# Dividing VectorE's long 16-bit operations in a counting sort on Trainium2

### What is the reference?

```python
# x: 12500 x 256; src, dst, edge_weight: 200000 edges
h = layernorm(x) @ weight
x = x + segment_sum(edge_weight[:, None] * h[dst], src, 12500) + b     # rows = src, cols = dst
xn = layernorm(x) * gamma + beta
w_full = softmax over the top 2 of 8 of (xn @ Wr + br), spread over the 8 experts
x = x + sum over e of w_full[:, e] * (gelu(xn @ W1[e] + b1[e]) @ W2[e] + b2[e])
```

### What was edited?

Each of the long operations is written as several over neighbouring groups of the same tiles: the one-hot of the bins in five parts (of its 14 groups), each product and the halving in two, each comparison with `hi` in three, each value product in two. The semaphore of the operation is raised by the last part. `lohot` and the smaller folds stay whole.

```diff
--- before.py
+++ after.py
@@ -61,6 +61,14 @@
 PARTS_W = 6
 PIECES = 4
 PTILES = CHUNK // PIECES
+
+
+def parts(n, count):
+
+    return [slice(n * k // count, n * (k + 1) // count) for k in range(count)]
+
+
+HOT_PARTS, FOLD_PARTS, HI_PARTS, VAL_PARTS = 5, 2, 3, 2
 CROWS = 32
 assert CHUNK * P + BINS * (RUN - 1) <= HI * LO and NCH <= CROWS
 MAXRUNS = (COLS * P + BINS * NCH * (RUN - 1)) // RUN
@@ -1229,10 +1237,14 @@
             dve.wait_ge(s_numbers, 1)
 
             def one_hot(j, to):
-                cols = bins16[:, bass.ds(CHUNK * j, CHUNK)].rearrange("p (g c) -> p g c", c=GRP)\
-                    .unsqueeze(2).broadcast_to([P, GRPS, BINS, GRP])
-                v.tensor_tensor(to, numbers[:, :, :].unsqueeze(1).broadcast_to([P, GRPS, BINS, GRP]), cols,
-                                ALU.is_equal).then_inc(s_hot, 1)
+
+                for g in parts(GRPS, HOT_PARTS):
+                    n = g.stop - g.start
+                    cols = bins16[:, bass.ds(CHUNK * j + g.start * GRP, n * GRP)].rearrange("p (g c) -> p g c", c=GRP)\
+                        .unsqueeze(2).broadcast_to([P, n, BINS, GRP])
+                    last = v.tensor_tensor(to[:, g], numbers[:, :, :].unsqueeze(1).broadcast_to([P, n, BINS, GRP]), cols,
+                                           ALU.is_equal)
+                last.then_inc(s_hot, 1)
 
             def bins_of(q):
                 cols = slice(q * QCOLS, (q + 1) * QCOLS)
@@ -1378,11 +1390,18 @@
 
                 h = GRPS // 2
                 dve.wait_ge(s_evac, GRPS * j + h)
-                v.tensor_tensor(place[:, 0:h], place[:, 0:h], hot[:, 0:h], ALU.mult).then_inc(s_sort, 1)
+                for g in parts(h, FOLD_PARTS):
+                    last = v.tensor_tensor(place[:, g], place[:, g], hot[:, g], ALU.mult)
+                last.then_inc(s_sort, 1)
                 dve.wait_ge(s_evac, GRPS * j + GRPS)
-                step("prod_b", v.tensor_tensor(place[:, h:GRPS], place[:, h:GRPS], hot[:, h:GRPS], ALU.mult))
+                for g in parts(h, FOLD_PARTS):
+                    g = slice(h + g.start, h + g.stop)
+                    last = v.tensor_tensor(place[:, g], place[:, g], hot[:, g], ALU.mult)
+                step("prod_b", last)
                 n = BINS // 2
-                step("half", v.tensor_tensor(fold[:, :, :, :], place[:, :, 0:n, :], place[:, :, n:2 * n, :], ALU.add))
+                for g in parts(GRPS, FOLD_PARTS):
+                    last = v.tensor_tensor(fold[:, g], place[:, g, 0:n, :], place[:, g, n:2 * n, :], ALU.add)
+                step("half", last)
                 if more:
                     chunk_hot(j + 1)
                 if scale:
@@ -1399,11 +1418,11 @@
 
                 def against(n, hot_ap, values):
 
-                    v.tensor_tensor(hot_ap, steps16[:, 0:2 * n].rearrange("p (n c) -> p n c", c=2).unsqueeze(1)
+                    return v.tensor_tensor(hot_ap, steps16[:, 0:2 * n].rearrange("p (n c) -> p n c", c=2).unsqueeze(1)
                                     .broadcast_to([P, hot_ap.shape[1], n, 2]),
-                                    values.unsqueeze(2).broadcast_to([P, hot_ap.shape[1], n, 2]), ALU.is_equal).then_inc(s_sort, 1)
-
-                against(LO // 2, lohot[:, :, :].rearrange("p t (n c) -> p t n c", c=2), lo2[:, :, :])
+                                    values.unsqueeze(2).broadcast_to([P, hot_ap.shape[1], n, 2]), ALU.is_equal)
+
+                against(LO // 2, lohot[:, :, :].rearrange("p t (n c) -> p t n c", c=2), lo2[:, :, :]).then_inc(s_sort, 1)
                 dve.wait_ge(s_sort, done(SORT, "lohot", j))
                 if b:
                     records(j - 1, 0, None if is_first(i) else i)
@@ -1411,14 +1430,19 @@
                     records(j - 1, 1, None if isinstance(i, int) and i == 1 else i - 1)
                 dve.wait_ge(s_vals2, j + 1)
                 for s in range(PIECES):
-                    t = slice(s * PTILES, (s + 1) * PTILES)
                     if s >= 2 or not (is_first(i) and b == 0):
                         dve.wait_ge(s_moved, PIECES * j + s - 1)
-                    against(HI // 2, hihot[:, s % 2].rearrange("p k (n c) -> p k n c", c=2), hi2[:, t, :])
-                    wide = [P, PTILES, PARTS_W, LO // 2, 2]
-                    v.tensor_tensor(lovals[:, s % 2].rearrange("p k w (n c) -> p k w n c", c=2),
-                                    lohot[:, t, :].rearrange("p t (n c) -> p t n c", c=2).unsqueeze(2).broadcast_to(wide),
-                                    vals2[:, t].unsqueeze(3).broadcast_to(wide), ALU.mult).then_inc(s_sort, 1)
+                    for k in parts(PTILES, HI_PARTS):
+                        t = slice(s * PTILES + k.start, s * PTILES + k.stop)
+                        last = against(HI // 2, hihot[:, s % 2, k].rearrange("p k (n c) -> p k n c", c=2), hi2[:, t, :])
+                    last.then_inc(s_sort, 1)
+                    for k in parts(PTILES, VAL_PARTS):
+                        t = slice(s * PTILES + k.start, s * PTILES + k.stop)
+                        wide = [P, k.stop - k.start, PARTS_W, LO // 2, 2]
+                        last = v.tensor_tensor(lovals[:, s % 2, k].rearrange("p k w (n c) -> p k w n c", c=2),
+                                               lohot[:, t, :].rearrange("p t (n c) -> p t n c", c=2).unsqueeze(2).broadcast_to(wide),
+                                               vals2[:, t].unsqueeze(3).broadcast_to(wide), ALU.mult)
+                    last.then_inc(s_sort, 1)
 
             def node_stats(i):
                 dve.wait_ge(s_xin, 16 * (i + 1) + (16 if is_last(i, BODIES) else 0))
```

### What does the profiler show before the change?

One profiled execution on the slowest core, in us unless ns is written; L12 is line 12 of the kernel. 1 busy time (PEld: TensorE's weight loads), 2 busy tenths in 40 slices (PEclk: granted clock), 3 DMA queues, 4 the chain that ended last, 5 costly groups with the idle time before them and its releaser, 6 DMA issues.

```text
span 4269.3 us, 63761 instructions
## 1 busy us (share of the span) xinstructions
PE 3071.6 (72%) x15672; PEld 1938.7 (45%) x15673; DVE 2845.5 (67%) x6737; ACT 851.9 (20%) x1745; POOL 2867.7 (67%) x2607
## 2 busy tenths in 40 slices
PE   6676777774776776767777677777775444999994
PEld 3354445443333333333333333333433444888984
DVE  8899999994555555555555555555545774777773
ACT  0234443431000000000000000000002663444442
POOL 0077777787777777777777777777772775555553
PEclk9688888886666666776666766767655556999997
DMA  0123111011333333333333333333378433555556
GB/s 27 51 92 108 56 35 35 26 37 41 105 105 103 104 105 104 105 105 102 105 105 107 107 106 106 107 106 106 107 88 181 147 106 110 90 92 90 94 91 162
DMA packets 222959, 401.31 MB, mean 94 GB/s; under 512 B 54167, under 2 KB 155340, under 8 KB 220356
## 3 DMA queue, kind: packets, MB, share of 16 engines
q0 software_dynamic: 137216, 282.92, 28.0%
q1 hardware_dynamic: 78020, 100.02, 7.7%
q10 hardware_dynamic: 7552, 16.78, 1.1%
HBM read 303.88 MB, written 108.73 MB: 97 GB/s over the span
## 4 chain that ended last, share of the span: by engine, by line
PE 48%; DVE 19%; issue 19%; POOL 6%; DMA 3%; DVEq 2%; ACT 0%; SPq 0%; POOLq 0%; ACTq 0%
PE psum L857 32%; PE psum L901 11%; POOL expert_in L659 3%; DVE lovals L1419 2%; POOL rows L644 2%; DVE rows L1402 2%; DVE lohot L1490 2%; PE psum L757 1%; DMA rows<-h_rows,fold 1%; DMA sums<-rows,node_st 1%; DVE hot L1234 1%; DVE fold L1385 1%; DVE place L1381 1%; DVE place L1383 1%; DVE acc L1499 1%
## 5 line engine op out<-in xcount | busy, mean ns | idle before, releaser
L857 PE MATMUL psum<-rows,lohot 128*128 128x256 f32 x3456 | 1598.5, 583 | 610.4 <-DVE lohot L1490 350.8
L644 POOL DMA_INDIRECT rows<-h_rows,fold x1728 | 1659.7, 960 | 550.4 <-issue 465.2
L857 PEld LDWEIGHTS psum<-rows,lohot 128*128 128x128 f32 x3456 | 781.3, 269 | 1406.0 <-DVE lohot L1490 721.8
L1499 DVE TENSOR_TENSOR acc<-acc,psum 128x256 f32 x1728 | 727.9, 421 | 819.5 <-PE psum L857 804.8
L620 POOL DMA_INDIRECT runs_out<-rec_out,addr x448 | 640.6, 1430 | 383.1 <-issue 375.7
L1490 DVE TENSOR_SCALAR lohot<-ramp,fold 128x128 f32<-128x128 f32 x1728 | 618.2, 363 | 168.9 <-issue 162.9
L683 POOL DMA_INDIRECT sums<-rows,node_st x212 | 333.6, 1574 | 297.0 <-DVE rows L1763 216.9
L1107 ACT CAST fold<-psum 128x32 int32<-128x32 f32 x54 | 10.1, 186 | 2096.8 <-PE psum L840 2061.2
L659 POOL DMA_INDIRECT expert_in<-rows,slot_st x196 | 226.5, 1156 | 125.9 <-issue 63.2
L757 PE MATMUL psum<-lovals,rows 128*128 128x192 bf16 x3136 | 288.0, 247 | 30.4 <-DVE lovals L1419 30.3
L901 PE MATMUL psum<-acc,late 128*128 x2544 | 286.5, 273 | 6.5 <-DVE late L1748 6.5
(11 more groups left out here) (248 smaller groups left out, 2800.9 us busy)
## 6 DMA issues: line engine op xcount, KB each, us to landing
rows<-h_rows,fold POOLq DMA_INDIRECT x1728, 2.8
late<-expert_in SPq DMA_DIRECT2D x106, 260.0 KB, 3.0
sums<-acc SPq DMA_DIRECT2D x7, 1792.0 KB, 15.8
out_dram<-sums SPq DMA_DIRECT2D x4, 3125.0 KB, 26.3
acc<-in_x_dram SPq DMA_DIRECT2D x13, 896.0 KB
h_rows<-late SPq DMA_DIRECT2D x42, 256.0 KB
acc<-in_L_ffn_W_dram ACTq DMA_DIRECT2D x16, 512.0 KB, 8.7
weight_pairs<-acc ACTq DMA_DIRECT2D x8, 1024.0 KB, 5.2
```

The source lines that it names most:

```text
L644: pool.indirect_dma_start(out=rows[:, slot_k, :], out_offset=None, in_=h_rows[:, :], in_offset=bass.IndirectOffsetOnAxis(ap=rec_idx[:, b, ...
L857: mm(bank[k % 4][:, 0:D], pick[:, k % 4, :], rows[:, k % PER, :], start=True, stop=True).then_inc(s_sum, 1)
L1499: v.tensor_tensor(at, at, bank[k % 4][:, 0:D], ALU.add).then_inc(s_acc, 1)
```

### How fast was the old version?

| | |
|---|---|
| median of three runs | 4274.35 us |
| the profiled execution | 4271.35 us, span 4269.3 us |
| VectorE (DVE) busy over the span | 2845.5 us, 67% |
| TensorE (PE) busy, mean granted clock | 3071.6 us, 72%; 0.736 |
| GpSimd (POOL) busy | 2867.7 us, 67% |
| VectorE busy, 574 to 632 us (two chunks of the sort) | 55.81 of 58 us |
| GpSimd busy, the same stretch | 46.40 of 58 us |
| a scatter of the sort on GpSimd (L620, x448) | mean 1430 ns |
| histogram one-hot and `hot` (L1234, x56) | 128x5488, mean 3016 ns |
| products and halving (L1381, L1383, L1385, x28 each) | 128x2744, mean 1569, 1583, 1588 ns |
| comparison with `hi` (L1402, x112) | 128x3584, mean 2022 ns |
| value products (L1419, x112) | 128x2688, mean 1553 ns |

### What was expected?

VectorE was taken to bound the histogram and sort. 644 added instructions at 0.07 us cost 45 us, less 9 us of GpSimd lag and 4 us of TensorE waits: 32 us more, 4306 us, range 4280 to 4332 us.

### Did it help?

The kernel now needs 0.78% more time.

The changed kernel takes 4306.16 us (median of four runs, 4303.31 to 4310.27 us); before, run beside it, takes 4274.38 us (4266.06 to 4277.47 us). The ratio is 1.0078, with a 95% interval from 1.0061 to 1.0096; the medians differ by 31.8 us, slower. The profiled execution took 4303.31 us, with a span of 4301.6 us and a mean granted clock of 0.738 (before 0.736).

What follows compares the result with a forecast made beforehand.

Steps and rivals of the forecast that it cites:

- VectorE bounds the stage: Histogram and sort, first 1,000 us: VectorE never rests, waiting for TensorE only 11.9 us in the sort; additions lengthen the stage.
- an added instruction costs 0.07 us: VectorE's stream: about 162 ns fixed, 0.09 us hidden, about 0.07 us left; 644 added instructions cost 45 us.
- the sum: Whole kernel: 45 - 9 - 4 = 32 us slower, giving 4306 us.
- waits for TensorE would take up some 4 us: VectorE: longer stretches between pieces take up some 4 us of the waits for TensorE.
- GpSimd would lag less and give back up to 9 us at the end of the sort: After the last addresses: scatters end earlier than 1030.3 us, taking up to 9 us off VectorE's wait for GpSimd.
- shorter operations let scatters in sooner: Sort: scatters average 1.43 us, 0.97 us once VectorE is quiet; they seem let in at ends of VectorE's operations.
- The way to the other side: VectorE: a following instruction of its kind costs only about 0.01 us; additions 6 us, 13 us come back, about 4267 us.

### Why was the prediction right?

The main cause is the number of VectorE's instructions. The change adds 644 of them to an engine that hardly rests through the histogram and the sort (busy for 55.8 of 58 us over two chunks of the sort), and takes no element away. Each costs 0.07 us: the one-hot of the histogram, where GpSimd scatters nothing, went from 2.92 to 3.20 us by four more instructions. 644 x 0.07 us is 45 us; about 8 us of waits for TensorE and 7.6 us at the sort's end come back, and the kernel became 31.8 us slower.

- That VectorE bounds the stage, so that what is added to its stream is added to the time: right. The start up to the sort grew by 5.2 us and the sort by 32.3 us.
- That an added instruction costs 0.07 us, taken from one whole operation (162 ns fixed, of which 0.09 us is hidden behind the operation before): right, and the term that carries the sum. With four times as many added instructions the sort cost 0.068 us for each of 2212, once the waits are taken out. The Trainium skill has a figure for it in "Perfetto Trace Analysis", section "Optimizing Scalar/DVE Operations": about 60 ns of an instruction on SBUF, while the length that a profile shows has about twice that, since the half for the acknowledgement of the write overlaps with the next instruction. By that page the estimate would be 644 x 0.06 = 39 us. The traces agree in kind and are a little higher: 162 ns fixed, 68 to 70 ns paid.
- That waits for TensorE would take up some 4 us, a size given without a working: right in kind, undersized. In the sort they fell by 5.3 us (11.9 to 6.6 us), and in the histogram by another 2.9 us (9.5 to 6.6 us), which the sum had left out.
- That GpSimd would lag less and give back up to 9 us at the end of the sort: right, 7.6 us. Its ramp, the first instruction behind its last scatter, came 22.7 us after VectorE's last addresses, for 30.3 us before. With sixteen scatters of a chunk cut to two, in both kernels, nothing came back there, and the divided kernel stood 36.8 us behind at the ramp in place of 29.9 us: the 7 us are GpSimd's. It is not the full 9 us since GpSimd still lagged by some 2 us when it came to the last chunk. The reason given, that shorter operations let scatters in sooner, holds on average at this size of part (with two scatters of a chunk 1.20 us each for 1.45 us), but not in general: with four times as many added instructions they took 1.91 us for 1.43 us. And it is not the whole of the 7.6 us: from the last addresses but one to the last VectorE now takes 20.8 us for 19.4 us, which gives GpSimd 1.4 us more to catch up.
- The sum then reads 45 - 8 - 8 = 29 us against 32 us forecast and 32 us measured; the stages behind the ramp add 2.4 us in the two profiled runs, less than the runs of one kernel differ by (11 us). That the forecast and the measurement agree to within 1 us is therefore in part luck: the two terms that come back were off by about 4 and 1 us, and 2.4 us lie behind the ramp, where the change does nothing.
- The way to the other side, that a following instruction costs only about 0.01 us, did not come: one-hots, comparisons and value products each showed 0.07 us.

The rival that was open after the result, that the loss comes from GpSimd being let in more often, fell: with an eighth of the scatters the sort lost 31.8 us by the division, and 32.3 us with all of them.

What the change does for GpSimd is real: a scatter of the sort takes 1.27 us on average for 1.43 us. But GpSimd is not what the stage waits for, apart from its last 30 us, so 72 us less of its time in 448 scatters were worth 7.6 us.

### What carries over to other kernels?

Dividing an operation costs its fixed price once for each added part, on the engine that runs it; read that price from two operations that follow each other without a wait (length less overlap less elements), and multiply by the count before anything else. Dividing to let another engine in can pay only where that other engine ends the stage: look which wait ends last, and which of the operations bring the time back. Here the comparisons and value products alone, with 336 of the 644 added instructions, brought back 6.4 of the 7.6 us. Whether dividing those of the last chunks alone would do was not tried.

### What did the runs show of the hardware?

That shorter operations of VectorE always let GpSimd in sooner does not hold. In the kernel with 14, 7, 7 and 7 parts some scatters that start under the value products (parts of 384 elements) or the comparisons (parts of 512) are held very long: 19 of the 448 take more than 8 us. The one shown lasts until the next chunk's products are through and its halving (L1403, from 667.29 us) is under way. Timeline of that kernel around 650 us, GpSimd's scatters and VectorE's groups of seven instructions; spans on GpSimd are rough, but the start of the next scatter, 18.73 us later, says the same:

```profile
648.34 1.04 POOL L628 DMA_INDIRECT runs_out<-rec_out,addr  x1 [0.30 <-issue]
648.78 1.96 DVE L1442 TENSOR_TENSOR lovals<-lohot,vals 128x384 bf16<-128x384 bf16 x7
649.68 18.43 POOL L628 DMA_INDIRECT runs_out<-rec_out,addr  x1 [0.31 <-issue]
...
668.41 1.18 POOL L628 DMA_INDIRECT runs_out<-rec_out,addr  x1 [0.30 <-issue]
669.46 3.91 DVE L1245 TENSOR_TENSOR hot<-numbers,bins 128x392 bf16<-128x392 bf16 x14 [0.17 <-DVE fold L1403]
669.89 1.04 POOL L628 DMA_INDIRECT runs_out<-rec_out,addr  x1 [0.30 <-issue]
```

More than 50 instructions of VectorE ended in those 18 us (three times seven comparisons, three times seven value products, fourteen products) before the scatter did; the next one that started under a one-hot, in parts of 392 elements, took 1.04 us again. The 448 scatters took 855.5 us in that kernel, 568.6 us in the changed one, 640.6 us before. The changed kernel has such holds too, though only two, of 14.2 us each; before the change no scatter took more than 2.9 us. The scatters' row in the kernel with the most parts, and one of the two holds of the changed kernel:

```profile
L628 POOL DMA_INDIRECT runs_out<-rec_out,addr x448 | 855.5, 1910 | 369.0 <-issue 364.7 <-DVE addr L1381 4.3
```

```profile
443.51 14.17 POOL L628 DMA_INDIRECT runs_out<-rec_out,addr  x1 [2.08 <-issue]
```

The Trainium skill says in "SBUF — State Buffer", section "Summary: rules for kernel authors", that of a VectorE instruction with two inputs in SBUF and a GpSimd instruction that reads SBUF the second to issue is blocked until the first has finished. The stretched scatters before, 1.43 us on average for 0.97 us alone, agree with that, if a scatter counts as such a read, which no run here shows; a hold over more than 50 instructions goes beyond one instruction. Why a few scatters are held so long, and most are not, was not tried.
